# Mixture-of-experts block: expert choice and token dispatch in parts of 8, 8 and 16 tiles, norms moved to ScalarE, weight row subtracted by an accumulating DMA

## The edit

- Choice, ranking and slot rows are done for tiles 0 to 7, 8 to 15 and 16 to 31 (`SEG`) instead of two halves of 16; VectorE's order is relisted around it. Dispatch goes by eight tiles, first and second choice separately, without the `PACE_*` waits.
- Norms: groups 0 and 2 on VectorE, the other six on ScalarE (`Identity` with a scale and a bias; VectorE makes the bias for each tile); none on GpSimd.
- Weight row 127 is loaded alone, negated by GpSimd, written to DRAM, and added to the loaded weights by one accumulating DMA issued by GpSimd; the 11 `fold` matmuls go. The weights are loaded ahead of x groups 4 to 7, whose loads wait for the negated row. The rows of the weight array are rotated by one on the host.
- TensorE, ScalarE and VectorE run the dense work in a new order.
- Tail: pieces 4 and 5 of the nine are added by GpSimd, the other seven by VectorE; piece 7 can be fetched one step of coverage earlier (`DONE` has one more entry).

```diff
-POOLED = (4, 5)
+BY_ACT = (1, 3, 4, 5, 6, 7)
+BY_DVE = (0, 2)
+SEG = ((0, 8), (8, 16), (16, 32))
+SEG_BANK = (4, 7, 4)
+SEG_GROUPS = (2, 4, 8)
...
-DONE = (HT, HT + 8, HT + 12, NT)
+DONE = (HT, HT + 8, HT + 12, HT + 14, NT)
 LV = len(DONE) + 1
 TAIL = tuple((c, 2) for c in range(0, C - 2, 2)) + ((C - 2, 1), (C - 1, 1))
+TAIL_POOL = (4, 5)
+TAIL_DVE = (0, 1, 2, 3, 6, 7, 8)
...
-G_BANK = (4, 7)
-PACE_UP = {0: 4, 1: 5, 4: 6, 14: 8, 18: 9, 20: 10, 23: 11, 25: 12, 27: 13, 42: 16, 43: 17, 48: 18, 49: 19, 54: 20, 56: 21, 58: 22, 59: 23, 62: 24}
...
+            sp.dma_start(row0[:], d["w13"][P - 1:P, :].rearrange("a (p w) -> (a p) w", p=P)).then_inc(l_r0, 16)
+            sp.dma_start(wbd[:].rearrange("p a b -> p (a b)"), d["wqk"]).then_inc(l_ws, 16)
+            sp.dma_start(w13, d["w13"]).then_inc(l_w13, 16)
+            sp.wait_ge(k_neg, 1)
+            sp.dma_start(ndram.rearrange("a (p w) -> (a p) w", p=P), row0[:]).then_inc(d_neg, 16)
             for g in range(4, NG):
                 load_x(g)
-            sp.dma_start(wbd[:].rearrange("p a b -> p (a b)"), d["wqk"]).then_inc(l_ws, 16)
...
+            pool.wait_ge(l_r0, 16)
+            pool.tensor_scalar(row0[:], row0[:], -1.0, None, ALU.mult).then_inc(k_neg, 1)
             pool.wait_ge(l_ws, 16)
             pool.tensor_tensor(wbd[:], wbd[:], kc[:, K_BLK:K_BLK + P].rearrange("p (a b) -> p a b", a=1)
                                .to_broadcast([P, 3, P]), ALU.mult).then_inc(k_wbd, 1)
-            for g in POOLED:
-                pool.wait_ge(s_rs, g // 2 + 1)
-                for t in range(g * GT, (g + 1) * GT):
-                    ins = pool.tensor_scalar(XR[:, t, 0:P], X[:, t, :], mv[:, t, 0:1], rstd[:, t:t + 1],
-                                             ALU.subtract, ALU.mult)
-                ins.then_inc(s_xp, 1)
+            pool.wait_ge(l_w13, 16)
+            pool.wait_ge(d_neg, 16)
+            pool.dma_start(w13, ndram.to_broadcast([P, NE * F2]), accum_op=ALU.add, max_dma_last_dim=NE * F2).then_inc(d_fold, 16)
             ch.sync()
 
-            n = 0
-            for h in range(2):
-                for k in range(2):
-                    pool.wait_ge(s_idx, 2 * h + k + 1)
-                    pool.wait_ge(s_cw, 2 * h + k + 1)
-                    for q in range(2):
-                        part = slice(h * HT + q * QT, h * HT + (q + 1) * QT)
-                        if k == 1:
-                            pool.wait_ge(d_sc[0][h][q], 16 * QT)
-                            ch.sync(pool.tensor_copy(XR[:, part, TOK:CWT + 1], alt[:, part, :]))
-                        for t in range(part.start, part.stop):
-                            if n in PACE_UP:
-                                pool.wait_ge(s_up, PACE_UP[n])
-                            if n in PACE_Y:
-                                pool.wait_ge(s_y, PACE_Y[n])
-                            if n in PACE_W:
-                                pool.wait_ge(s_w, PACE_W[n])
-                            if n in PACE_Z:
-                                pool.wait_ge(s_z, PACE_Z[n])
-                            pool.indirect_dma_start(xslot, bass.IndirectOffsetOnAxis(ap=idx[:, k, t:t + 1], axis=0),
-                                                    XR[:, t, :], None).then_inc(d_sc[k][h][q], 16)
-                            n += 1
+            def dispatch(k, i):
+
+                h = min(i, 2)
+                tiles = slice(i * QT, (i + 1) * QT)
+                pool.wait_ge(s_ix[k], h + 1)
+                pool.wait_ge(s_cw, 2 * h + 1 + k)
+                if k == 1:
+                    pool.wait_ge(d_sc[0][i], 16 * QT)
+                    ch.sync(pool.tensor_copy(XR[:, tiles, TOK:CWT + 1], alt[:, tiles, :]))
+                for t in range(tiles.start, tiles.stop):
+                    pool.indirect_dma_start(xslot, bass.IndirectOffsetOnAxis(ap=idx[:, k, t:t + 1], axis=0),
+                                            XR[:, t, :], None).then_inc(d_sc[k][i], 16)
+
+            for i in (0, 2):
+                dispatch(0, i)
+                dispatch(0, i + 1)
+                dispatch(1, i)
+                dispatch(1, i + 1)
...
+            pool.wait_ge(s_za, NG)
+            pool.wait_ge(s_ax, NG)
+            for n, i in enumerate(TAIL_POOL):
+                c, w = TAIL[i]
+                o = X[:, c * CL:(c + w) * CL, :]
+                pool.wait_ge(d_yl[i], 16)
+                pool.tensor_tensor(o, landing(c, w)[:, :, 0, :], o, ALU.add).then_inc(g_f1, 1)
+                pool.wait_ge(g_f1, n + 1)
+                pool.tensor_tensor(o, o, landing(c, w)[:, :, 1, :], ALU.add).then_inc(g_f2, 1)
 
...
+                if any(g // 2 == q for g in BY_ACT):
+                    dve.wait_ge(s_rs, q + 1)
+                    dve.scalar_tensor_tensor(out=nmr[:, q * QT:(q + 1) * QT], in0=mv[:, q * QT:(q + 1) * QT, 0], scalar=-1.0,
+                                             in1=v, op0=ALU.mult, op1=ALU.mult).then_inc(s_nm, 1)
...
             def split(q):
                 dve.wait_ge(s_wh, q + 1)
+                if q == 0:
+                    dve.wait_ge(s_sm, 2 * NB)
                 cols = slice(q * WQ, (q + 1) * WQ)
-                dve.tensor_tensor(w13l[0:WP, cols], PS[0:WP, 5, 0:WQ], w13h[0:WP, cols].bitcast(F32), ALU.subtract).then_inc(s_wl, 1)
+                dve.tensor_tensor(w13l[0:WP, cols], w13[0:WP, cols], w13h[0:WP, cols].bitcast(F32), ALU.subtract).then_inc(s_wl, 1)
...
+            stats(0)
+            stats(1)
+            stats(2)
+            invert(0)
+            norm(0)
+            stats(3)
+            invert(1)
+            norm(2)
+            peak(0)
+            shift(0)
+            tied(0)
+            top_rank(0)
+            top_mask(0)
+            strike(0)
+            stats(4)
+            stats(5)
+            peak2(0)
+            tied2(0)
+            ranks2(0)
+            low_rank(0)
+            low_mask(0)
+            both(0)
+            rank(0)
+            invert(2)
+            weigh(0)
+            stats(6)
+            index(0, 0)
+            stats(7)
+            index(1, 0)
+            peak(1)
+            shift(1)
+            tied(1)
+            invert(3)
+            top_rank(1)
+            top_mask(1)
+            strike(1)
+            peak2(1)
+            tied2(1)
+            ranks2(1)
+            low_rank(1)
+            low_mask(1)
+            both(1)
+            rank(1)
             weigh(1)
-            gated_up(2, 0)
-            third(1)
-            gated_up(2, 1)
-            rank(1)
-            add_z(1)
-            score(0)
             index(0, 1)
             index(1, 1)
+            peak(2)
+            shift(2)
+            tied(2)
+            top_rank(2)
+            top_mask(2)
+            strike(2)
+            peak2(2)
+            tied2(2)
+            ranks2(2)
+            low_rank(2)
+            low_biases()
+            low_mask(2)
+            both(2)
+            rank(2)
+            gated(0, 0)
+            index(1, 2)
+            score(0)
+            gated(1, 1)
             tally(0)
+            add_z(0)
+            weigh(2)
+            index(0, 2)
...
+            def norm(g):
+
+                act.wait_ge(s_nm, 1 + sum(2 * q < g - g % 2 and (2 * q in BY_ACT or 2 * q + 1 in BY_ACT) for q in range(NG // 2)))
+                for t in range(g * GT, (g + 1) * GT):
+                    ins = act.activation(XR[:, t, 0:P], X[:, t, :], ACT.Identity, bias=nmr[:, t:t + 1], scale=rstd[:, t:t + 1])
+                ins.then_inc(s_xp, 1)
...
             def high(q):
-                act.wait_ge(s_w, q + 1)
-                act.activation(w13h[0:WP, q * WQ:(q + 1) * WQ], PS[0:WP, 5, 0:WQ], ACT.Copy).then_inc(s_wh, 1)
+                act.wait_ge(d_fold, 16)
+                act.activation(w13h[0:WP, q * WQ:(q + 1) * WQ], w13[0:WP, q * WQ:(q + 1) * WQ], ACT.Copy).then_inc(s_wh, 1)
...
-            def fold(q):
-
-                if q:
-                    pe.wait_ge(s_wl, q)
-                else:
-                    pe.wait_ge(l_w13, 16)
-                    pe.wait_ge(s_za, 2)
-                pe.matmul(PS[:, 5, 0:WQ], kc[:, K_FOLD:K_FOLD + P], w13[:, q * WQ:(q + 1) * WQ],
-                          start=True, stop=True).then_inc(s_w, 1)
...
             pe.wait_ge(l_kc, 16)
+            bias(0)
+            bias(1)
             turn(0)
-            bias(0)
             turn(1)
             logits(0)
             logits(1)
+            turn(2)
+            turn(3)
             pe.wait_ge(l_sw, 16)
             early(0)
-            turn(2)
-            turn(3)
-            early(1)
             logits(2)
             logits(3)
+            early(1)
             early(2)
+            rank(0)
             early(3)
             turn(4)
-            early(4)
-            bias(1)
+            turn(5)
+            bias(2)
             logits(4)
-            turn(5)
-            rank(0)
-            early(5)
             logits(5)
             turn(6)
             turn(7)
+            rank(1)
```

(182 more changed lines are left out.)

302 lines of the change are left out of this document (140 added, 162 removed).

## The program it belongs to

```python
def reference(x, ...):
    xn = _layernorm(x, axis=-1)
    x = x + attn(xn, Wq, Wk, Wv) + ffn(xn, ...)

# attn: 16 heads of 8; the softmax runs over the 16 chunks
    diag_scores = einsum('cthd,cthd->cth', q, k) / sqrt(128)
    probs = softmax(diag_scores, axis=0)
    attn = probs[..., None] * v.sum(axis=1)[:, None, :, :]

# ffn: top 2 of 16 experts (inner width 176), and one shared expert (352)
    scores = softmax(xf @ gate_w + gate_b)
    top_vals, top_idx = top_k(scores, 2)
    cw = (one_hot(top_idx, 16) * top_vals[..., None]).sum(axis=1)
    h = einsum('td,edh->teh', xf, w1) + b1
    g = einsum('td,edh->teh', xf, w3) + b3
    y = einsum('teh,ehd,te->td', silu(h) * g, w2, cw) + cw @ b2
    z = silu(xf @ sw1 + sb1) * (xf @ sw3 + sb3) @ sw2 + sb2
```

## Baseline

| | |
|---|---|
| median of 3 runs | 225.02 us (224.74 to 229.07) |
| the profiled execution, its own time | 226.77 us |
| its span in the profile | 224.9 us |
| busy: PE / VectorE / ScalarE / GpSimd | 205.8 / 177.8 / 117.0 / 152.5 us |
| the 64 dispatches L410 / the 79 result writes L419, busy | 62.4 / 75.9 us |
| granted TensorE clock, mean | 0.968 |

### Its profile

The page is one execution under the profiler, slowest core; times in us unless marked ns, Lnnn a source line. Parts: engine busy times, 40 slices in busy tenths (PEclk is TensorE's granted clock), DMA queues, the critical chain, the costliest instruction groups (busy, mean ns, idle before and its releaser), DMA issues.

```text
span 224.9 us, 4839 instructions
## 1 busy us (share of the span) xinstructions
PE 205.8 (92%) x1303; PEld 165.2 (73%) x1303; DVE 177.8 (79%) x497; ACT 117.0 (52%) x336; POOL 152.5 (68%) x171
## 2 busy tenths in 40 slices
PE   7899989999999999997999999999999999999500
PEld 6656568755678467446899999999999989998400
DVE  5897897989979889998477777777777766776695
ACT  2329798514222733342466667676766656675200
POOL 8215547877777777777777777777777776676710
PEclk9969999999999999999999999999999999999955
DMA  6999931111354863111123433443434678494277
GB/s 157 360 346 438 218 102 60 55 57 61 107 152 127 282 157 85 66 53 55 66 73 103 121 111 110 108 118 100 126 104 124 179 217 280 110 275 109 109 240 249
DMA packets 27579, 33.57 MB, mean 149 GB/s; under 512 B 4818, under 2 KB 23506, under 8 KB 27202
## 3 DMA queue, kind: packets, MB, share of 16 engines
q1 hardware_dynamic: 20788, 21.28, 33.3%
q0 software_dynamic: 4576, 9.91, 12.9%
q10 hardware_dynamic: 2192, 2.10, 2.7%
HBM read 18.94 MB, written 14.33 MB: 148 GB/s over the span
## 4 chain that ended last, share of the span: by engine, by line
issue 34%; PE 24%; POOL 21%; DMA 11%; DVE 5%; ACT 3%; SPq 1%; POOLq 0%
POOL xslot L410 16%; POOL ydram L419 5%; DMA ydram<-fw 4%; DMA fw<-xslot 4%; PE PS L942 3%; PE PS L941 3%; DMA kc<-in_kc 3%; PE PS L910 3%; DVE X L744 3%; PE PS L974 2%; PE PS L960 2%; PE PS L961 2%; DVE X L742 2%; PE PS L929 2%; PE PS L898 1%
## 5 line engine op out<-in xcount | busy, mean ns | idle before, releaser
L419 POOL DMA_INDIRECT ydram<-fw x79 | 75.9, 960 | 26.1 <-issue 24.0
L410 POOL DMA_INDIRECT xslot<-XR,idx x64 | 62.4, 975 | 23.9 <-issue 17.1
L1122 PE MATMUL PS<-fw 89*128 (+1 forms) x316 | 48.6, 275 | 0.1
L1122 PEld LDWEIGHTS PS<-fw 89*128 89x128 f32 (+1 forms) x316 | 41.4, 190 | 0.7 <-issue 0.5
L727 DVE TENSOR_TENSOR prod<-prod,PS 128x176 f32<-128x176 f32 x79 | 26.7, 338 | 19.1 <-ACT prod L874 19.0
L874 ACT ACTIVATE prod<-PS 128x176 f32<-128x176 f32 x79 | 25.1, 318 | 17.7 <-PE PS L1101 17.7
L870 ACT ACTIVATE rxh<-PS 128x128 fp32r<-128x128 f32 x79 | 22.0, 278 | 21.6 <-PE PS L1091 21.6
L1101 PE MATMUL PS<-w13h,rxh 128*128 x79 | 32.4, 410 | 0.1
L878 ACT ACTIVATE fw<-PS 88x256 f32<-88x256 f32 x79 | 30.0, 380 | 0.6 <-PE PS L1111 0.6
L731 DVE TENSOR_SCALAR fw<-PS,fw 128x128 f32<-128x128 f32 x79 | 27.7, 351 | 1.5 <-PE PS L1122 1.4
L723 DVE TENSOR_TENSOR rxl<-PS,rxh 128x128 fp32r<-128x128 f32 x79 | 23.0, 291 | 6.9 <-ACT rxh L870 1.6
(11 more groups left out here) (139 smaller groups left out, 328.8 us busy)
## 6 DMA issues: line engine op xcount, KB each, us to landing
fw<-xslot SPq DMA_DIRECT2D x79, 72.0 KB, 2.1
fw<-in_w SPq DMA_DIRECT2D x1, 2816.0 KB, 16.7
X<-in_x SPq DMA_DIRECT2D x8, 256.0 KB, 6.7
XR<-ydram SPq DMA_DIRECT2D x4, 512.0 KB, 4.8
out<-X ACTq DMA_DIRECT2D x7, 256.0 KB, 2.4
fw<-in_w SPq DMA_DIRECT2D x1, 1536.0 KB, 18.4
xnT<-ydram SPq DMA_DIRECT2D x3, 512.0 KB, 4.4
ydram<-fw POOLq DMA_INDIRECT x79, 2.4
```

What stands on the lines that cost most here:

```text
L410: pool.indirect_dma_start(xslot, bass.IndirectOffsetOnAxis(ap=idx[:, k, t:t + 1], axis=0), XR[:, t, :], None).then_inc(d_sc[k][h][q], 16)
L419: pool.indirect_dma_start(ydram, bass.IndirectOffsetOnAxis(ap=RX[:, v, TOK:TOK + 1].bitcast(I32), axis=0), yb[:, v, :], None).then_inc(d_y ...
L1122: ins = pe.matmul(PS[:, 6 + b, 0:P], raT[0:n, b, k * P:(k + 1) * P], w2[0:n, bass.ds(e * 2 * P + k * P, P)], start=(k == 0), stop=(k == 1))
```

## Forecast, written ahead of the run

From 30 us on, GpSimd's issue of 143 indirect DMAs was taken as the bound, 184.3 us nearly without a gap. Sum: 225.0 - 6.3 (start) + 1 (stall) + 0.5 (middle) - 1.2 (tail) = 219.0 us, range 215 to 224.

## Timing with the edit

The edit cost 4.8% of the run time.

The changed kernel takes 236.55 us (median of 10 runs, 235.87 to 238.37) against 226.76 us before in the same runs: a ratio of 1.048, 95% interval 1.043 to 1.052. It is 9.8 us slower; 219.0 us was forecast. The span of the profiled execution grew from 224.9 to 234.3 us. Some executions of one kernel are some per cent slower than the rest; ratios and their intervals leave those out, and a trace shows one execution only.

What follows compares the result with a forecast made beforehand.

Steps and rivals of the forecast that it cites:

- the tail: From the last issue's end to VectorE's last add, 8.1 us: two of nine pieces on GpSimd, about 1.2 us less.
- the hand-over from dispatches to result writes: On GpSimd's stream between last dispatch and first result write: experts must be ready about 6 us earlier; 0.5 us loss.
- the start: Up to the first dispatch: first choice begins near 12.5 us, its index ends near 24 us; gain 6.3 us.
- The stall of 1 us: Early dispatches: second part of eight must be indexed by 34 us, with ScalarE's norms and table loads in that path.
- The middle: Dense work on TensorE: loses 11 folds, 9.5 us, which covers experts being ready earlier if VectorE keeps up; 0.5 us loss.
- The rival that the prediction priced at 230 us: Accumulating DMA in the dispatches' queue delays first dispatches and splits, experts start 8 us late; chance of slower 0.07.

## Review

### Why the prediction was wrong

The forecast was 219.0 us, faster; the change made the kernel 9.8 us slower (236.55 against 226.76 us, ratio 1.048). Two things did that; runs took back the first whole and most of the second. Handing two of the nine tail pieces to GpSimd cost 5.4 us: with the old tail the changed kernel took 231.14 us. A fall of TensorE's clock between 30 and 43 us cost 3 to 4 us: with the old tail and filler matmuls in TensorE's gaps it took 227.15 us, level with the kernel before (ratio 1.000, 0.994 to 1.006).

Against the forecast, term by term from the traces: the tail was to gain 1.2 us and lost 5.4 (6.6 us off); the hand-over from dispatches to result writes was to lose 0.5 and lost 6.4 (5.9 off); the start was to gain 6.3 and gained 4.3 (2.0 off); the dispatches were to lose 1 in a stall and lost 2.6 by taking longer (1.6 off). The kernel before itself was 1.7 us slower in this comparison than the 225.0 us that the sum started from.

**The tail was the largest error.** The prediction took VectorE's nine pieces as what ends the kernel, gave two of them to an engine that it thought free, and counted 1.2 us of gain. It followed only the adds and the landing of the last results. GpSimd was not free to end late: its queue closes with a drain that ended 9.1 to 9.2 us after its last instruction in every trace read. Before, GpSimd stopped at 214.6 us, its drain ended at 223.7 us, and the last stores landed after that, so the drain was hidden with 1.0 us to spare. After, its adds ran to 224.96 us, the drain to 234.1 us, and the span ended at 234.3 us, though all output had landed by 230.9 us. The new tail put into the kernel before made that kernel slower too, by a ratio of 1.026 (1.019 to 1.034). Of the 5.4 us, by the traces, 3.2 are this drain, 1.1 the slower adds and 1.1 that the last output landed 3.1 instead of 2.0 us after VectorE's last add.

The help itself was also worth nothing. While both engines added, VectorE's adds of 512 columns took 1.6 to 2.05 us instead of 0.69 and GpSimd's 1.27 to 1.7 us. VectorE's seven pieces took 12.7 us (215.08 to 227.82), where nine alone had taken 11.0 (211.80 to 222.77); counted from the last result write, VectorE's last add ended after 9.2 us instead of 8.1. The Trainium skill, page "SBUF — State Buffer", section "Who interferes with whom", says that a VectorE instruction with two SBUF inputs contends with a GpSimd instruction that reads SBUF; the trace agrees, with 2.05 us against 0.69.

**The start was right in kind, too large in size.** The prediction had the first index ready near 24 us and booked 6.3 us, which is the distance from 24 to the old first dispatch at 30.36 us. But in both traces the dispatch starts 0.9 us after its index is ready (29.45 and 30.36 us before, 25.10 and 26.02 after), so an index at 24 us would have gained 5.5 us. The first dispatch went at 26.02 us, 4.3 us earlier. VectorE lost 3.1 us waiting for x group 4, loaded behind the expert weights. The stall of 1 us forecast before the second part did not come. Not forecast was that the 64 dispatches took 84.9 us instead of 82.3: 14 of them took 1.06 to 1.45 us, most of the others 0.96; before there were 3 such. What made them longer was not tested. So the last dispatch ended only 1.8 us earlier. Loading x first moved the first dispatch to 24.9 us and the time hardly at all (236.22 us).

**The middle failed in its condition.** The prediction said that GpSimd's stream moves as a whole as long as the experts are ready, that 9.5 us of folds taken from TensorE cover that, and allowed 0.5 us. Instead GpSimd idled 6.7 us between the last dispatch and the first result, where it had idled 0.3 before: the term of 0.5 us measured 6.4, and all that the earlier start had won was lost in that hole. The forecast held TensorE's work to be a sum of matmul times from rows at full speed. In the new order TensorE had gaps in 20 to 35 us, the longest 1.76 us, waiting for norms in ScalarE's queue. Its granted clock was at full speed, 2.4 GHz, from 16 us until the longest gap began at 29.6 us (16 gate matmuls in 1.96 us) and at the lower level, 1.2 GHz, from there until about 43 us (the same count in 3.54 us). The Trainium skill, page "TensorE: Matmul & The Clock Gate", section "What's actually happening", has it that the slow level is the default and that activity releases it; the trace agrees in that the clock came back at 43 us, with TensorE busy 10.00 of 10 us in 40 to 50 us. Eight filler matmuls, which are more work for TensorE, were put into the changed kernel with the old tail. There the low stretch became 3.4 us long instead of 10.2, the median 4.0 us less (3.2 by the ratios to the kernel before), and the first result write came at 113.4 instead of 118.6 us. With four groups' norms moved back to VectorE the clock still fell and the time was 238.13 us.

The price of a low clock shows in the kernel before too. Of its 33 executions beside the experiments, the ten with a mean clock of 0.943 to 0.951 took 229.3 us in the median, the sixteen with 0.964 or more took 226.0 us. What brings the clock down is not shown. It fell in the new order with gaps, in the new order with the fillers in them (29.2 us, TensorE busy 9.79 of 10 us before), and in one execution of the old order, where no wait of TensorE from 18 to 46 us was over 0.3 us.

The rival that the prediction priced at 230 us, the accumulating DMA holding up the first dispatches and the splits, did not happen in that way: the DMA took 26.0 us, but no trace shows an instruction waiting for it. Whether its traffic lengthened dispatches was not tested; no run put the folds back.

**What of the expected gain is still missing** with the old tail and the fillers was read, not tested. In that kernel the dispatches end 3.4 us earlier than before (109.3 us), and GpSimd then waits 4.1 us. TensorE ended the shared expert's last up matmul at 97.9 us, but the first result was ready only at 112.6 us, 14.6 us later; before, from the same matmul to the first result were 12.2 us (99.7 to 111.9 us). VectorE's timeline of the changed kernel, where the order is the same, shows its last product (L617), with the last four splits of the weights and a memset behind it:
```profile
103.68 1.41 DVE L617 SCALAR_TENSOR_TENSOR sS<-PS,kc,sS 128x512 f32<-128x512 f32 x2
105.00 1.90 DVE L662 TENSOR_TENSOR w13l<-fw,w13h 127x512 fp32r<-127x512 f32 x3
107.06 0.48 DVE L578 MEMSET fw<- 32x512 f32 x1 [0.16 <-DVE w13l L662]
107.58 0.69 DVE L662 TENSOR_TENSOR w13l<-fw,w13h 127x512 fp32r<-127x512 f32 x1
```
TensorE's timeline of it:
```profile
105.02 0.45 PE L1214 MATMUL PS<-kc,fw 128*128 128x128 f32 x1 [2.88 <-DVE sS L617]
105.26 4.23 PE L1122 MATMUL PS<-sw,sS 128*128 128x128 f32 x24
```
TensorE idles 2.88 us until that product is there, and the 24 matmuls behind the gap take 4.23 us, where 24 of the same took 2.92 us at full clock at 110.74 us. With the old tail and the fillers the same gap is 2.88 us and the 24 matmuls take 4.42 us; before, there is no such gap and they take 2.84 us. The splits come behind the product, so they do not make this gap. That the fold's time was given back at this hand-over is a reading. Leaving 2.8 us of VectorE's adds out of the dense stage gave only 225.92 us against 227.15, with overlapping intervals, so VectorE's queue is not the only limit there.

### What to carry to other kernels

Before an engine gets work in the tail, look at its closing drain, not only at its last instruction: an engine with nothing to do at the end can be the one that must not work late. Work taken from an engine is no gain if it leaves a gap in its place. Where a reordering makes TensorE wait in several small pieces, read the granted clock of the stretch before adding up matmul times. Fillers are a cheap thing to try there; in this kernel they paid and moving the norms did not. An earlier start of the limiting stream must be followed to its next hand-over; here all of it was lost in one hole.

### What the runs showed of the hardware

GpSimd's drain at the end of the block ended 9.1 to 9.2 us after its last instruction, whether that was an indirect DMA (before, and all kernels with the old tail) or an add (all with the new one). TensorE's clock fell with gaps no longer than 1.76 us in 20 to 35 us, where it was otherwise mostly busy (8.25 of 10 us in 20 to 30 us), and with the gaps filled it still fell for 3.4 us (9.79 of 10 us busy). The accumulating DMA of 2.8 MB took 26.0 us from issue to landing, 1.57 us of GpSimd's time, and in 20 to 40 us the DMA engines were fully busy; the plain load of the same bytes took 11.7 us. Its row of the page:
```profile
fw<-ndram POOLq DMA_DIRECT2D x1, 2816.0 KB, 26.0
```
No instruction is seen waiting for it: ScalarE first read its result at 51.6 us, after it had landed at about 44 us.
